# Output projection of a Perceiver block in three split products, with four one-row inputs laid out on the host

## The edit

- The output weights wo and the values oT are split into fp32r high and low parts: wo by GpSimd, oT by VectorE. Each of the 8 products becomes three, hi hi, hi lo and lo hi.
- bo, bout, bdt and dskip arrive as 128 equal rows from DRAM, in place of one row that the load repeats for each partition.
- One more product with zeros runs at the start.
- Behind delta, the turned sums of a half are taken straight after its row sums, not after both.

```diff
-WARM = [6, 1, 1, 1, 3]
+WARM = [7, 1, 1, 1, 3]
...
-                sync.dma_start(dst[:], ins[src].partition_broadcast(P)).then_inc(sig[f"{src}_in"], 16)
+                sync.dma_start(dst[:], ins[src]).then_inc(sig[f"{src}_in"], 16)
...
+            pool.wait_ge(sig["wo_in"], 16)
+            pool.wait_ge(sig["scores_ready"], UNITS)
+            for i in range(2):
+                some = slice(i * PAIRS // 2, (i + 1) * PAIRS // 2)
+                pool.tensor_copy(wo_hi[:, some], wo[:, some]).then_inc(sig["wo_hi"], 1)
+                pool.wait_ge(sig["wo_hi"], i + 1)
+                pool.tensor_tensor(wo_lo[:, some], wo[:, some], wo_hi[:, some].bitcast(F32), ALU.subtract) \
+                    .then_inc(sig["wo_lo"], 1)
...
-                for c in range(4 * half, 4 * half + 4):
-                    if c % 4 == 0:
-                        pe.wait_ge(sig["oT_ready"], half + 1)
-                    if c == 6:
-                        pe.wait_ge(sig["oT_ready"], half + 2)
-                    last = pe.matmul(bank(2, D), oT[:, c, :], wo[:, c, :], start=(c == 0), stop=(c == PAIRS - 1))
+                pe.wait_ge(sig["wo_hi"], half + 1)
+                pe.wait_ge(sig["wo_lo"], half + 1)
+                quarters = [(4 * half, 4)] if half == 0 else [(4, 2), (6, 2)]
+                for i, (first, n) in enumerate(quarters):
+                    pairs = range(first, first + n)
+                    pe.wait_ge(sig["oT_hi"], half + i + 1)
+                    for c in pairs:
+                        for w in (wo_hi, wo_lo):
+                            pe.matmul(bank(2, D), oT_hi[:, c, :], w[:, c, :], start=(c == 0 and w is wo_hi), stop=False)
+                    pe.wait_ge(sig["oT_lo"], half + i + 1)
+                    for c in pairs:
+                        last = pe.matmul(bank(2, D), oT_lo[:, c, :], wo_hi[:, c, :], start=False, stop=(c == PAIRS - 1))
...
-            for c in range(DC):
-                last = pe.matmul(bank(3, P, c * P), delta[:, c * P:(c + 1) * P], tri_after, start=True, stop=True)
+                last = pe.matmul(bank(3, P, i * P), delta[:, i * P:(i + 1) * P], tri_after, start=True, stop=True)
...
-            def values_copy(first, n, summed):
+            def values_high(i, first, n, summed):
...
+            def values_low(i, first, n):
+
+                dve.wait_ge(sig["oT_hi"], i + 1)
+                for pair in range(first, first + n):
+                    b, at = values_place(pair)
+                    last = dve.scalar_tensor_tensor(oT_lo[:, pair, :], bank(b, P, at), cols["bv"][:, pair:pair + 1],
+                                                    oT_hi[:, pair, :].bitcast(F32), ALU.add, ALU.subtract)
+                last.then_inc(sig["oT_lo"], 1)
...
-            values_copy(0, 4, 2)
+            values_high(0, 0, 4, 2)
             probs_low(UNITS - 1)
             add_last_key(UNITS - 2)
+            values_low(0, 0, 4)
             add_last_key(UNITS - 1)
             first_difference(0)
-            values_copy(4, 2, 3)
-            values_copy(6, 2, 4)
+            values_high(1, 4, 2, 3)
+            values_low(1, 4, 2)
+            values_high(2, 6, 2, 4)
+            values_low(2, 6, 2)
             first_difference(1)
```

More of the change, by code:

```diff
@@ L60 @@
 scores_ready max_ready exp_done inv_ready probs_ready p_turned pT_hi pT_lo z_summed zT_ready
-o_summed oT_ready attn_summed x1_ready stats2_ready var2_ready ln2_ready rstd2_ready shift2_ready xn2_ready xn2_in_psum x1b_ready
+wo_hi wo_lo o_summed oT_hi oT_lo attn_summed x1_ready stats2_ready var2_ready ln2_ready rstd2_ready shift2_ready xn2_ready xn2_in_psum x1b_ready
 x1_turned rx1T_ready dt_summed bc_summed bc_ready v_ready sp_exp sp_ln delta_ready du_ready rows_summed rows_ready first_logs last_logs r_summed rT_ready
@@ L170, in perceiver_block @@
         (zT,), in_zT = region("weighted_context", DC * H * P, [("zT", [P, DC, H, P])])
-        oT = sb("oT", [P, PAIRS, P])
+        oT_hi = sb("oT_hi", [P, PAIRS, P], F32R)
         aT = sb("aT", [P, DC, NS])
@@ L190, in perceiver_block @@
         w += in_turned([(n, [P, DC, NCH, P], F32) for n in ("decay2", "decay3")])
+        wo_hi, wo_lo = in_qk_lo([(n, [P, PAIRS, D], F32R) for n in ("wo_hi", "wo_lo")])
         driven = in_qk_lo([(f"driven{c}", [P, DC, NCH, P], F32) for c in range(CH)])
@@ L205, in perceiver_block @@
             (n, [P, 2, P], F32) for n in ("whole0", "whole1", "low_sums0", "low_sums1")] + [("inv3", [P, DC, NCH, P], F32)])
+        _, oT_lo = in_ctxT([("in_front_of_oT_lo", [P, DC * F + 8 * P], F32), ("oT_lo", [P, PAIRS, P], F32R)])
         whole, low_sums, inv_w3 = sums[:2], sums[2:4], sums[4]
@@ L573, in _ @@
             weighted_context(UNITS - 1)
-            pe.wait_ge(sig["wo_in"], 16)
             project(0)
@@ L1002, in add_last_key @@
                 last.then_inc(sig["zT_ready"], 1)
-            def values_copy(first, n, summed):
+            def values_high(i, first, n, summed):
                 dve.wait_ge(sig["o_summed"], summed)
                 b, _ = values_place(first)
-                dve.tensor_tensor(oT[:, first:first + n, :], bank(b, n * P).rearrange("p (j n) -> p j n", j=n),
-                                  spread(cols["bv"][:, first:first + n], 2, P), ALU.add).then_inc(sig["oT_ready"], 1)
+                dve.tensor_tensor(oT_hi[:, first:first + n, :], bank(b, n * P).rearrange("p (j n) -> p j n", j=n),
+                                  spread(cols["bv"][:, first:first + n], 2, P), ALU.add).then_inc(sig["oT_hi"], 1)
+            def values_low(i, first, n):
[5 more added lines that the diff above has]
+                last.then_inc(sig["oT_lo"], 1)
             def first_difference(c):
@@ L1174, in repeated_inputs @@
                                   for i in (0, 2 * NCH, 3 * NCH)]),
-        "bo": a["L0_xattn_bo"], "bout": a["L0_attn_b_out"],
-        "wxT": wx.T, "wdt": np.concatenate([a["L0_attn_W_dt"], np.zeros((2 * NS, D), wx.dtype)]), "bdt": a["L0_attn_b_dt"], "dskip": a["L0_attn_D"], "wout": by_partition(a["L0_attn_W_out"]),
+        **{n: np.broadcast_to(a[of], (P, D)) for n, of in (("bo", "L0_xattn_bo"), ("bout", "L0_attn_b_out"),
+                                                            ("bdt", "L0_attn_b_dt"), ("dskip", "L0_attn_D"))},
+        "wxT": wx.T, "wdt": np.concatenate([a["L0_attn_W_dt"], np.zeros((2 * NS, D), wx.dtype)]), "wout": by_partition(a["L0_attn_W_out"]),
         "k0": by_partition(a["L0_ffn_k0"]), "k1": by_partition(a["L0_ffn_k1"]), "k2": by_partition(a["L0_ffn_k2"])}
```

## What the kernel has to compute

```python
x = x + xattn(layernorm(x), ctx)   # 16 heads of 64, 257 keys;  z @ Wo + bo ends it
x = x + scan(layernorm(x))         # delta = softplus((x@Wx)[:, :64] @ Wdt + b_dt)
                                   # dA_cumsum = exp(suffix sums of delta * A), A = -exp(A_log)
                                   # xs = cumsum(dB_u * dA_cumsum) / (dA_cumsum + 1e-12)
                                   # y = (xs . C + u*D) @ W_out + b_out
x = x + ffn(layernorm(x))          # three products with +1/-1 weights, relu between
# x: (32, 32, 256) float32, ctx: (32, 257, 256), z: (32, 32, 1024), Wo: (1024, 256)
```

## The kernel as it stood

| | us |
|---|---|
| median of 2 runs | 91.89 (91.85 to 91.93) |
| the profiled execution | 90.83 |
| its span, slowest core (all: 87.3 to 88.5) | 88.5 |
| TensorE matmul busy | 81.6 (92%) |
| VectorE, ScalarE, GpSimd busy | 62.1, 57.1, 39.2 |
| low part or delta of 128x128 from PSUM on VectorE (L1067) | 0.29 each |
| output projection, 8 products (L548, 16 records) | 3.9 |
| GpSimd, 128x512 subtraction to fp32r (L310) | 1.28 each |
| GpSimd, 128x516 copy to fp32r (L316) | 0.61 each |
| ScalarE done with the weights ahead of a_rows | 48.2 |
| last zT of VectorE (L998) | 45.56 to 46.44 |
| VectorE done with delta times u (L1079), driven begins at | 59.03 |
| issue of bo, bdt, dskip by SyncE | 2.75, 3.16, 2.95 each |
| DMA rate in 43 to 45 us | 293 GB/s |

### One profiled run, no edit

One profiled execution on the slowest core, in us unless ns is written; L12 is line 12 of the kernel. 1 busy time (PEld: TensorE's weight loads), 2 busy tenths in 40 slices (PEclk: granted clock), 3 DMA queues, 4 the chain that ended last, 5 costly groups with the idle time before them and its releaser, 6 DMA issues.

```text
span 88.5 us, 1749 instructions; the slowest of 8 cores (87.3 to 88.5 us)
## 1 busy us (share of the span) xinstructions
PE 81.6 (92%) x629; PEld 70.7 (80%) x630; DVE 62.1 (70%) x148; ACT 57.1 (65%) x134; POOL 39.2 (44%) x41
## 2 busy tenths in 40 slices
PE   6999898989999999999999959877999999999980
PEld 2349797879999999998998839536798988999970
DVE  0285556599999889889665763886998933885850
ACT  5020440788657869879998496599999714826630
POOL 3000489979967899230000074999993000000000
PEclk9999999999999999999999999999999999999999
DMA  1989999999999899649972000000000000000001
GB/s 26 197 178 293 307 268 326 290 314 337 326 296 352 244 326 225 49 83 119 219 337 113 6 0 0 0 0 0 0 7 0 0 0 0 0 7 0 0 0 59
DMA packets 5127, 11.74 MB, mean 133 GB/s; under 512 B 576, under 2 KB 2176, under 8 KB 4608
## 3 DMA queue, kind: packets, MB, share of 16 engines
q1 hardware_dynamic: 5120, 11.64, 47.8%
HBM read 11.51 MB, written 0.13 MB: 132 GB/s over the span
## 4 chain that ended last, share of the span: by engine, by line
PE 32%; DMA 32%; POOL 15%; ACT 6%; SPq 5%; issue 3%; DVE 3%; DVEq 0%; POOLq 0%
DMA a_rows<-in_a_rows 22%; DMA ctxT_raw<-in_ctxT 9%; PE ps L700 9%; PE ps L636 8%; POOL ctx_lo L310 6%; POOL ctx_raw L327 6%; SPq L288 5%; PE ps L645 5%; ACT a_rows L828 3%; POOL ctxT_lo L310 2%; PE ps L726 2%; PE ps L409 2%; PE ps L410 2%; DVE driven L1085 1%; POOL ctxT_hi L316 1%
## 5 line engine op out<-in xcount | busy, mean ns | idle before, releaser
L751 ACT CAST qk_hi<-ps 128x512 fp32r<-128x512 f32 x8 | 4.3, 590 | 9.0 <-PE ps L465 9.0
L759 ACT ACTIVATE ps<-ps,neg_max 128x257 f32<-128x257 f32 x16 | 7.4, 464 | 3.6 <-DVE neg_max L973 3.6
L998 DVE TENSOR_SCALAR zT<-ps,rows 128x256 f32<-128x256 f32 x16 | 7.0, 478 | 1.9 <-PE ps L419 1.7
L636 PE MATMUL ps<-driven,tri_b 128*128 128x256 f32 x32 | 7.5, 384 | 0.5 <-DVE driven L1085 0.4
L700 PE MATMUL ps<-h,w 128*128 128x256 f32 x64 | 7.9, 283 | 0.0
L700 PEld LDWEIGHTS ps<-h,w 128*128 128x128 f32 x64 | 7.7, 188 | 0.0
L636 PEld LDWEIGHTS ps<-driven,tri_b 128*128 128x128 f32 x32 | 5.8, 190 | 2.3 <-issue 1.7
L371 POOL TENSOR_SCALAR w<-w_raw,sign 128x2048 fp32r<-128x2048 f32 x1 | 2.0, 1968 | 12.6 <-DVE w_raw L1015 12.6
L966 DVE TENSOR_TENSOR qk_lo<-ps,qk_hi 128x512 fp32r<-128x512 f32 x8 | 5.2, 684 | 3.2 <-ACT qk_hi L751 3.2
L419 PE MATMUL ps<-ctxT_hi,qk_hi 128*128 128x258 f32 x32 | 7.2, 307 | 0.3 <-DVE qk_lo L966 0.3
L1093 DVE SCALAR_TENSOR_TENSOR terms<-ps,bc,inv 128x256 f32<-128x256 f32 x16 | 6.6, 477 | 0.3 <-ACT inv L880 0.3
(11 more groups left out here) (151 smaller groups left out, 228.7 us busy)
## 6 DMA issues: line engine op xcount, KB each, us to landing
a_rows<-in_a_rows SPq DMA_DIRECT2D x1, 1536.0 KB, 19.7
ctxT_raw<-in_ctxT SPq DMA_DIRECT2D x4, 258.0 KB, 8.0
wq<-in_wq SPq DMA_DIRECT2D x4, 256.0 KB, 5.7
wkT<-in_wk SPq DMA_DIRECT2D x4, 256.0 KB, 7.4
ctx_raw<-in_ctx SPq DMA_DIRECT2D x4, 256.0 KB, 9.4
k<-in_k SPq DMA_DIRECT2D x1, 1024.0 KB, 12.2
wv<-in_wv SPq DMA_DIRECT2D x1, 1024.0 KB, 14.6
wo<-in_wo SPq DMA_DIRECT2D x1, 1024.0 KB, 18.0
```

The costliest lines, as they stand in the source:

```text
L636: last = pe.matmul(bank(NUM_BANK[half % len(NUM_BANK)], D, j * D), tri_b[:, c * NCH + n, :], driven[c][:, :, n, :], start=True, stop=True)
L759: last = act.activation(exps, exps, ACT.Exp, bias=neg_max[:, u % PB, gi:gi + 1], accum_out=row_sum[:, u % PB, gi:gi + 1])
L998: last = dve.tensor_scalar(zT[:, c, half * H // 2:(half + 1) * H // 2, b * L:(b + 1) * L], bank(context_bank(u), 2 * P, c * 2 * P).rearran ...
```

## On the chip

Faster: a run takes 1.7% less time than it did.

| | before | after |
|---|---|---|
| median | 91.17 us (10 runs) | 89.69 us (11 runs) |
| ratio | | 0.9833 (95%: 0.9796 to 0.9870) |
| profiled execution, slowest span | 90.83, 88.5 us | 89.66, 87.9 us |
| median of the eight spans | 87.85 us | 87.4 us |

The spans explain only a part: in the profiled executions the slowest span fell by 0.6 us, the time by 1.2 us. Unless said otherwise, its times are medians, and its ratios are taken, over the executions within 1.5% of the kernel's fastest in which neither half of the chip was slower than the other. One chip (the padded kernel and the changed one beside it) granted most cores a mean clock of 0.83 whatever the kernel, and its times are some 7 us up.

The account below looks back on a forecast made before the run. Two strands, ScalarE's behind a_rows and the projection to x1, bound the turning; 0.75 us gained there and at most 0.1 us from turned sums gave 91.9 - 0.8 = 91.1 us, range 90.4 to 91.9 us.

Parts of the forecast that it names:

- That only the stage around the projection changes the time: Whole kernel: only gains up to the turning and turned sums count; TensorE, full from 60.4 us, carries them to the end.
- That the projection itself brings nothing to x1: Output projection: twelve products cost 1.44 against 1.99 us, but VectorE's low parts and mask difference keep x1 near 51.7 us.
- That a late a_rows holds the turning of x1 on TensorE, and laying out the loads frees 0.75 us: ScalarE's strand before the turning: a_rows lands near 45 instead of 49.9 us, moving the turning from 53.01 to 52.25 us.
- That the turned sums bring at most 0.1 us, since VectorE is busy until 58.9 us: Behind delta: turned sums taken sooner gain at most 0.1 us, because VectorE is busy until 58.9 us anyway.
- That GpSimd's share is hidden: GpSimd, ahead of the projection: its 7 us of wo parts fit between 38 and 46 us, where it idles.

Follow-up runs that it names:

- the padded kernel: Kernel before with 8 small memsets more on VectorE and 5 more on GpSimd; 97.72 us against 98.39 us, ratio 0.9914.
- the changed one beside it: The changed kernel as it is, on the chip with most cores at clock 0.83; 97.00 us against 98.50 us for the kernel before.

## Afterwards

### Why the prediction was too small

The largest cause of the measured gain lies outside the part of the profile that the prediction summed. Of about 1.5 us (ratio 0.983, found in two comparisons), 0.6 us lie between the time and the slowest span and come with 13 more instructions on VectorE and GpSimd, whatever they compute. 0.2 us come from the turned sums, 0.3 us or so went with the four loads in one comparison that does not resolve it, and 0.4 us stay open. Besides, the sum started from 91.9 us, the median of two executions; ten gave 91.17 us, so 0.7 of the 1.4 us between 91.1 and 89.69 us is its starting number.

- **That only the stage around the projection changes the time.** This was the step that failed: the sum left out a term. The kernel before loads one or two 8 KB blocks of instructions per core 1.6 to 2.2 us after the last instruction of the span, and takes 2.4 to 2.5 us more than its slowest span. With the split projection two loads come at 59 and 85 us of the span, none behind it, and this excess is 1.8 us. The kernel before with nothing but 8 one-column memsets more on VectorE and 5 on GpSimd, as many instructions as the split adds there, had the same excess of 1.8 us against 2.38 us and a ratio of 0.9914 (0.9856 to 0.9972). That the added instructions shorten the time is shown by this; that they do so through the loads is argued from the loads' places alone. The Trainium skill, page "Runtime: NRT & Kernel Launch", section "Instruction fetch mechanics", says that a sequencer refills its instruction memory ahead of use, in blocks of 16 KiB, and that a taken branch to a target outside its window must first fetch it. The loads behind the span may be such fetches; the blocks on this queue measured 8 KB, while those on another queue, five in the span, measured 16 KB, and which branch asks for them was not shown. Only the two queues together were padded, so which of them matters is open too.
- **That the projection itself brings nothing to x1.** Right. It was forecast that VectorE's low parts and the mask difference ahead of x1 would leave x1 where it was. On core 0 the stretch from the first products of the values (zT with wv) to x1, the rows behind the projection, took 11.96 us before and 11.92 us after; with the split projection alone 11.93 us. On the slowest core after, the last product ends at 51.59 us and the mask difference at about 52.1 us, when x1 begins: VectorE's queue, not TensorE, sets it. This holds at a granted clock of 1.00; on cores at 0.83 the same stretch took 12.86 us with the split against 13.56 us without.
- **That a late a_rows holds the turning of x1 on TensorE, and laying out the loads frees 0.75 us.** The mechanism exists, but it was read from the slowest core alone. There a_rows landed at 49.9 us, and the turning came at 53.01 us, 1.4 us behind x1's start; on the other seven cores it came 0.57 us behind, with x1 its last wait. With 0.57 us core 4 would have ended near 87.6 us instead of 88.5, but core 2 ended at 88.3 us all the same, so even in that execution the late load cost 0.2 us, as an estimate from these spans, and not 0.75. Over the five profiles with the one-row loads and a clock near 1.00 ScalarE waited for a_rows on 11 of 40 cores and the turning was late on 2; over the three with the rows laid out it waited on 0 of 24. The loads laid out alone gave a ratio of 0.9997 (0.9946 to 1.0049); the changed kernel with one-row loads again took 90.00 us against 89.63 us. So this term was worth 0 to 0.4 us.
- **That the turned sums bring at most 0.1 us, since VectorE is busy until 58.9 us.** The size was off and its reason wrong. VectorE stood idle for 0.35 us ahead of driven, the input of the scan's first large products, waiting for ScalarE's decay, and ScalarE had copied rT first. With the copy sooner, x1 to driven fell from 6.56 to 6.33 us in the changed kernel, and to 6.35 us with this edit alone: 0.2 us.
- **That GpSimd's share is hidden.** Right: its last low part of wo ran from 43.04 to 45.44 us, and the second half of the projection wanted it at 49.76 us.
- **What stays open.** The slowest span fell by 1.2 us on one chip (89.05 to 87.8 us, medians), but the stretch from the first values to driven on a single core by 0.3 us. The rest goes with the chip: the slowest span of the kernel before was 88.2 us on one and 89.05 us on another, while the changed kernel with one-row loads had 88.05 and 88.2 us on the same two. Single cores differ by up to 2 us before 40 us, with waits for the first weights (1.2 us for wkT on one), and the time is that of the slowest of eight. Whether the change makes such late cores rarer, through the additional zero product or otherwise, was not separated; the zero product was never tried alone.

### What to carry to other kernels

Compare the measured time with the slowest span in every run: when the difference moves between two kernels, look at the instruction loads in and behind the span before crediting the arithmetic, and test it with instructions that compute nothing. Read a stage on all cores before taking the slowest core's last wait as the kernel's; the chain of one core shows an accident as readily as a rule. Loads that repeat one row of 1 KB for all partitions moved 43 GB/s here where the same bytes laid out moved 298 GB/s, which pays only if somebody waits for what is behind them.

### What the runs showed of the hardware

- Eight small memsets on VectorE and five on GpSimd made the kernel 0.6 us faster, outside the span: 2.38 us against 1.79 us (medians) between the time and the slowest span, with not one of 12 executions overlapping the 17 of the other kernel (1.75 to 1.86 and 2.06 to 2.50 us).
- Four loads of 128 KB, each repeating one row of 1 KB, held the core's transfers at 43 to 54 GB/s from 35 to 39 us on core 4, with the DMA engines 0.30 to 0.75 busy, and at 44 to 73 GB/s on cores 0 and 6. The same bytes as distinct rows, in packets of the same size class (2176 under 2 KB in both pages), went at 298 to 330 GB/s on core 6 of the changed kernel and at 203 to 336 GB/s on its cores 0 and 4.
- Two cores of one execution, both with a granted clock of 1.00, began their first values at 38.86 and 40.88 us. TensorE of the later one had waited 1.5 us for loads in the first 14 us, that of the earlier one not at all.
- From the first values to x1, eight plain float32 products against their split into 24 made 0.03 us of difference at a granted clock of 1.00 (11.96 and 11.93 us) and 0.7 us at 0.83 (13.56 and 12.86 us).
